# Plain passes in units of 8 tiles with 4 buffers, attention gathers in a ring of 3, and the last run of a tile in a fixed row

### What is the reference?

```python
agg0 = segment_sum(gelu(bn(x[dst]) @ W1 + b1), src) / count               # L0: mean over neighbours
x = layernorm(x + gelu(bn(concat([x, agg0])) @ W2 + b2))
msg = relu(concat([x[src], edge_mlp(edge_attr, weight)]) @ Wn1 + bn1) @ Wn2 + bn2
x = layernorm(x + segment_sum(msg, dst) + x)                              # L1: messages
h = relu(gcn(x, W1, b1)); x = layernorm(x + relu(gcn(h, W2, b2) + x))     # L2: two plain passes
ex = exp(score(q[src], k[dst], edge_type) - segment_max(score)[dst])      # L3: attention
alpha = ex / (segment_sum(ex, dst)[dst] + 1e-10)
x = layernorm(x + segment_sum(alpha * v[src], dst) @ Wout + bout)
# gcn(y, W, b) = segment_sum((y @ W)[src] * dinv[src] * dinv[dst], dst) + b, with self loops
```

### What was edited?

A row of the one-hot product is fixed: its column 127 is no longer rank 127 but `in_last`, which marks the edges of a tile's last run. So row 127 of every tile in `runs` holds the sum of the last run (once more, beside its place by rank), and the borders load these 1,568 rows with one plain DMA instead of 14 indirect ones. The messages fill that column in the same way, with small copies on VectorE. The plain passes take the units of 8 tiles and the four buffers of the messages. Attention keeps halves of 16 tiles, but has three buffers of gathered rows and of indices, and its loop body covers six halves (16 trips and two halves behind).

```diff
@@ setup @@
-    src_T = sb("src_T", [128, NT + 2 * HB], I32)
+    src_T = sb("src_T", [128, NT + 3 * HB], I32)
-    last_row = sb("last_row", [BP, BC], I32)
+    in_last = sb("in_last", [128, NT])
+            ch.link(nc.vector.tensor_tensor(in_last[:, :], rank_T[:, :], rank_bc[:, :], ALU.is_equal))
+            ch.link(nc.vector.scalar_tensor_tensor(in_last[:, :], rank_T[:, :], 0.0, in_last[:, :], ALU.is_ge, ALU.mult))
...
@@ edge_pass @@
-        got = sb(name + "_got", [TE, 2, HB, F], at=buf)
-        onehot = sb(name + "_onehot", [TE, 2, HB, TE], at=buf)
+        got = sb(name + "_got", [TE, 4, UT, F], at=buf)
+        onehot = sb(name + "_onehot", [TE, 4, UT, TE], at=buf)
         sums = sb(name + "_sums", [TE, 2, HB, F], at=buf)
+        idx4 = sb(name + "_idx", [TE, 4, UT], I32, at=buf)
+        rank4 = sb(name + "_rank", [TE, 4, UT], at=buf)
...
                 with pool.Fori(0, NPASS) as i:
-                    for s in range(2):
-                        pool.wait_ge(idx_ready[s].sem, idx_ready[s].at(i + 1))
+                    for v in range(4):
+                        pool.wait_ge(idx_ready[v].sem, idx_ready[v].at(i + 1))
                         pool.sem_inc(pause.sem, 1)
-                        for t in range(HB):
-                            if t == HB // 2:
-                                pool.sem_inc(pause.sem, 1)
-                            nc.gpsimd.indirect_dma_start(got[:, s, t, :], None, tab_in, bass.IndirectOffsetOnAxis(
-                                ap=idx_buf[:, s, t:t + 1], axis=0)).then_inc(gathered[s].sem, 16)
+                        for t in range(UT):
+                            nc.gpsimd.indirect_dma_start(got[:, v, t, :], None, tab_in, bass.IndirectOffsetOnAxis(
+                                ap=idx4[:, v, t:t + 1], axis=0)).then_inc(gathered[v].sem, 16)
             @block.vector
             def _(dve):
-                with dve.Fori(0, NPASS) as i:
-                    for s in range(2):
-                        dve.wait_ge(sums_ready[s].sem, sums_ready[s].at(4 * i))
-                        dve.sem_inc(pause.sem, 1)
-                        nc.vector.tensor_copy(idx_buf[:, s, :], src_T[:, halves(i, s)]).then_inc(idx_ready[s].sem, 1)
-                        nc.vector.tensor_copy(rank_buf[:, s, :], rank_T[:, halves(i, s)]).then_inc(dve_chain.sem, 1)
-                        dve.wait_ge(dve_chain.sem, dve_chain.at(2 * i + s + 1))
-                        for t in range(HB):
-                            ins = nc.vector.tensor_scalar(onehot[:, s, t, :], iota_run[:, :], rank_buf[:, s, t:t + 1],
-                                                          None, ALU.is_equal)
-                        ins.then_inc(onehot_ready[s].sem, 1)
+                def unit(i, v):
+                    n = 4 * i + v
+                    wait(dve, sums_ready[0], 2 * n - 6)
+                    dve.sem_inc(pause.sem, 1)
+                    tiles = bass.ds(n * UT, UT)
+                    nc.vector.tensor_copy(idx4[:, v, :], src_T[:, tiles]).then_inc(idx_ready[v].sem, 1)
+                    nc.vector.tensor_copy(onehot[:, v, :, TE - 1], in_last[:, tiles])
+                    nc.vector.tensor_copy(rank4[:, v, :], rank_T[:, tiles]).then_inc(dve_chain.sem, 1)
+                    dve.wait_ge(dve_chain.sem, dve_chain.at(n + 1))
+                    for t in range(UT):
+                        ins = nc.vector.tensor_scalar(onehot[:, v, t, 0:TE - 1], iota_run[:, 0:TE - 1], rank4[:, v, t:t + 1],
+                                                      None, ALU.is_equal)
+                    ins.then_inc(onehot_ready[0].sem, 1)
+                for v in range(4):
+                    unit(0, v)
+                with dve.Fori(1, NPASS) as i:
+                    for v in range(4):
+                        unit(i, v)
             @block.tensor
             def _(pe):
-                with pe.Fori(0, NPASS) as i:
-                    for s in range(2):
-                        pe.wait_ge(onehot_ready[s].sem, onehot_ready[s].at(i + 1))
-                        pe.wait_ge(gathered[s].sem, gathered[s].at(16 * HB * (i + 1)))
-                        pe.wait_ge(evacuated[s].sem, evacuated[s].at(4 * i))
-                        for t in range(HB):
-                            b = bank(4 * s + t // 4)
-                            ins = nc.tensor.matmul(b[:, (t % 4) * F:(t % 4 + 1) * F], onehot[:, s, t, :], got[:, s, t, :],
-                                                   start=True, stop=True)
-                            if t % 4 == 3:
-                                ins.then_inc(sums_ready[s].sem, 1)
+                def unit(i, v):
+                    n = 4 * i + v
+                    pe.wait_ge(onehot_ready[0].sem, onehot_ready[0].at(n + 1))
+                    pe.wait_ge(gathered[v].sem, gathered[v].at(16 * UT * (i + 1)))
+                    wait(pe, evacuated[0], 2 * n - 6)
+                    for t in range(UT):
+                        ins = nc.tensor.matmul(bank(2 * v + t // 4)[:, (t % 4) * F:(t % 4 + 1) * F], onehot[:, v, t, :],
+                                               got[:, v, t, :], start=True, stop=True)
+                        if t % 4 == 3:
+                            ins.then_inc(sums_ready[0].sem, 1)
+                for v in range(4):
+                    unit(0, v)
+                with pe.Fori(1, NPASS) as i:
+                    for v in range(4):
+                        unit(i, v)
...
@@ border_pass (B1, B2, B3) @@
+        last_rows = runs[(TE - 1) * NT:TE * NT, :].rearrange("(c p) f -> p c f", p=BP)
-            @block.gpsimd
-            def _(pool):
-                for k in range(BC):
-                    nc.gpsimd.indirect_dma_start(lasts[:, k, :], None, runs, bass.IndirectOffsetOnAxis(
-                        ap=last_row[:, k:k + 1], axis=0)).then_inc(gathered[0].sem, 16)
+                sp.dma_start(lasts[:, :, :], last_rows).then_inc(window_in[0].sem, 16)
                 sp.dma_start(firsts[:, :, :], first_rows).then_inc(loaded[0].sem, 16)
...
-                pe.wait_ge(gathered[0].sem, gathered[0].at(16 * BC))
+                pe.wait_ge(window_in[0].sem, window_in[0].at(16))
...
@@ message_pass, vector @@
+                        nc.vector.tensor_copy(last4[:, (u // 2 - 1) % 4, :], in_last[:, bass.ds(unit * UT, UT)])
...
+                        nc.vector.tensor_copy(onehot[:, r, :, TE - 1], last4[:, r // 2, (r % 2) * GT:(r % 2 + 1) * GT])
                         for t in range(GT):
-                            ins = nc.vector.tensor_scalar(onehot[:, r, t, :], iota_run[:, :],
+                            ins = nc.vector.tensor_scalar(onehot[:, r, t, 0:TE - 1], iota_run[:, 0:TE - 1],
                                                           rank4[:, r // 2, (r % 2) * GT + t:(r % 2) * GT + t + 1], None, ALU.is_equal)
...
@@ attention_pass @@
-        got = sb("a_got", [TE, 2, HB, TW], at=buf)
+        got = sb("a_got", [TE, 3, HB, TW], at=buf)
+        idx3 = sb("a_idx", [TE, 3, HB], I32, at=buf)
...
-        numbers = bank(2)[:, 0:TE]
+        numbers = bank(2)[:, 0:TE - 1]
+        TRIPS = 2 * NPASS // 6
+        def drive(eng, half):
+            with eng.Fori(0, TRIPS) as i:
+                for u in range(6):
+                    half(6 * i + u, u, 2 * i + u // 3, 3 * i + u // 2)
+            for u in range(2 * NPASS - 6 * TRIPS):
+                half(6 * TRIPS + u, u, 2 * TRIPS, 3 * TRIPS)
         with nc.Block() as block:
             @block.gpsimd
             def _(pool):
-                with pool.Fori(0, NPASS) as i:
-                    for s in range(2):
-                        pool.wait_ge(idx_ready[s].sem, idx_ready[s].at(i + 1))
-                        pool.sem_inc(pause.sem, 1)
-                        for t in range(HB):
-                            if t == HB // 2:
-                                pool.sem_inc(pause.sem, 1)
-                            nc.gpsimd.indirect_dma_start(got[:, s, t, :], None, table3, bass.IndirectOffsetOnAxis(
-                                ap=idx_buf[:, s, t:t + 1], axis=0)).then_inc(gathered[s].sem, 16)
+                def half(n, u, lap3, lap2):
+                    g = u % 3
+                    pool.wait_ge(idx_ready[g].sem, idx_ready[g].at(lap3 + 1))
+                    pool.sem_inc(pause.sem, 1)
+                    for t in range(HB):
+                        nc.gpsimd.indirect_dma_start(got[:, g, t, :], None, table3, bass.IndirectOffsetOnAxis(
+                            ap=idx3[:, g, t:t + 1], axis=0)).then_inc(gathered[g].sem, 16)
+                drive(pool, half)
...
+                for g in range(3):
+                    nc.vector.tensor_copy(idx3[:, g, :], src_T[:, g * HB:(g + 1) * HB]).then_inc(idx_ready[g].sem, 1)
+                def half(n, u, lap3, lap2):
+                    s, g = u % 2, u % 3
+                    tiles = bass.ds(n * HB, HB)
+                    ch = Chain(dve, dve_chain, PER, n)
+                    dve.wait_ge(sums_ready[s].sem, sums_ready[s].at(8 * lap2))
```

(177 more changed lines are left out.)

51 lines of the change are left out of this document (removed).

### Where does the old version spend its time?

The page is one execution under the profiler, slowest core; times in us unless marked ns, Lnnn a source line. Parts: engine busy times, 40 slices in busy tenths (PEclk is TensorE's granted clock), DMA queues, the critical chain, the costliest instruction groups (busy, mean ns, idle before and its releaser), DMA issues. The chain is left out here.

```text
span 12826.5 us, 133823 instructions
## 1 busy us (share of the span) xinstructions
PE 5379.1 (42%) x30532; PEld 4276.7 (33%) x30532; DVE 4496.4 (35%) x14208; ACT 2971.9 (23%) x5419; POOL 9146.6 (71%) x8648
## 2 busy tenths in 40 slices
PE   0233333333379999974322332322222323333333
PEld 0233233322255555543222222322222323323332
DVE  4233333333365555543111111211111333333334
ACT  4111111111255444432111110111111112222223
POOL 3588888888637777766777776777777657777773
PEclk6666666666689999986666666666666556666665
DMA  4455555555654444443333334333333433333333
GB/s 150 99 71 70 72 72 72 70 72 72 106 150 133 133 133 133 133 130 108 101 104 104 104 101 113 98 104 104 102 103 104 130 67 115 112 114 115 112 115 79
DMA packets 1282147, 1339.69 MB, mean 104 GB/s; under 512 B 407323, under 2 KB 1113665, under 8 KB 1231888
## 3 DMA queue, kind: packets, MB, share of 16 engines
q0 software_dynamic: 452864, 579.24, 23.7%
q1 hardware_dynamic: 681952, 690.23, 16.7%
q10 hardware_dynamic: 147248, 69.27, 2.2%
HBM read 711.82 MB, written 626.20 MB: 104 GB/s over the span
## 5 line engine op out<-in xcount | busy, mean ns | idle before, releaser
L1232 POOL DMA_INDIRECT E_got<-table,idx_buf x3136 | 2978.1, 950 | 1069.1 <-issue 972.9
L1483 POOL DMA_INDIRECT acc<-to_add,idx_buf x1568 | 2438.0, 1555 | 499.7 <-issue 251.2
L1260 PE MATMUL ps<-E_got,E_onehot 128*128 128x128 f32 x6272 | 1169.5, 372 | 2843.7 <-DMA E_got<-table,idx_buf 2843.7
L1260 PEld LDWEIGHTS ps<-E_got,E_onehot 128*128 128x128 f32 x6272 | 1133.2, 284 | 2880.2 <-issue 2880.2
L1675 POOL DMA_INDIRECT m_got<-table,idx x1568 | 1480.6, 944 | 735.9 <-issue 475.8
L2004 POOL DMA_INDIRECT a_got<-table,idx_buf x1568 | 1482.0, 945 | 578.2 <-issue 510.7
L1273 ACT ACTIVATE E_sums<-ps 128x512 f32<-128x512 f32 x784 | 468.1, 597 | 3552.5 <-PE ps L1260 3552.5
L1242 DVE COPY idx_buf<-src_T 128x16 int32 x196 | 40.8, 208 | 3218.1 <-PE ps L1260 3210.2
L1418 PE MATMUL ps<-same,s_onehot 128*128 128x128 bf16 x1568 | 224.3, 293 | 1373.4 <-ACT counts L1447 1373.4
L2089 PE MATMUL ps<-a_msg,a_onehot 128*128 128x136 f32 x3136 | 625.5, 375 | 353.6 <-DVE a_msg L2054 305.9
L1447 ACT ACTIVATE counts<-ps 128x512 f32<-128x512 f32 x392 | 233.8, 596 | 2268.8 <-DMA acc<-to_add,idx_buf 2066.5
(11 more groups left out here) (377 smaller groups left out, 10417.3 us busy)
## 6 DMA issues: line engine op xcount, KB each, us to landing
runs<-E_sums SPq DMA_DIRECT2D x196, 1024.0 KB
runs<-a_sums SPq DMA_DIRECT2D x98, 1088.0 KB
runs<-m_sums SPq DMA_DIRECT2D x98, 1024.0 KB
rows_in<-by_run ACTq DMA_DIRECT2D x800, 64.0 KB
rows_in<-by_run SPq DMA_DIRECT2D x784, 64.0 KB
E_got<-table,idx_buf POOLq DMA_INDIRECT x3136
ea<-edge_attr SPq DMA_DIRECT2D x97, 512.0 KB
L_parts<-acc SPq DMA_DIRECT2D x56, 462.0 KB
```

Source lines behind the costliest of these rows:

```text
L1232: nc.gpsimd.indirect_dma_start(got[:, s, t, :], None, tab_in, bass.IndirectOffsetOnAxis(ap=idx_buf[:, s, t:t + 1], axis=0)).then_inc(gathe ...
L1260: ins = nc.tensor.matmul(b[:, (t % 4) * F:(t % 4 + 1) * F], onehot[:, s, t, :], got[:, s, t, :], start=True, stop=True)
L1483: nc.gpsimd.indirect_dma_start(acc[k], bass.IndirectOffsetOnAxis(ap=idx_buf[:, s, t:t + 1], axis=0), to_add[:, s, t, :], None, compute_op= ...
```

### How long did it take before?

| | |
|---|---|
| time, median of 3 | 12825.86 us (12822.05 to 12829.69) |
| the profiled execution's own time | 12828.25 us |
| span of the profile | 12826.5 us |
| GpSimd busy | 9146.6 us (71%), 8648 instructions |
| TensorE busy, VectorE busy, ScalarE busy | 5379.1 (42%), 4496.4 (35%), 2971.9 us (23%) |
| granted TensorE clock, mean | 0.684 of full speed |
| software DMA queue (the gathers and scatters) | 452864 packets, 579.24 MB, 23.7% of 16 engines' span |

### What was expected?

The prediction took GpSimd's back-to-back gathers to bound the changed passes, with the borders also on the path. From 12826 us it took 45 for pauses and 44 for borders: 12737 us, range 12690 to 12805, 8 times in 10.

### Did it help?

The kernel now needs 1.0% less time.

The kernel with the change takes 12693.99 us (median of 4, 12690.01 to 12699.65) against 12826.23 us before (median of 4, 12822.05 to 12829.69): a ratio of 0.9897, 95% interval 0.988 to 0.9915, or 132 us less. The span of the profile falls from 12826.5 to 12697.9 us.

What follows compares the result with a forecast made beforehand.

Steps and rivals of the forecast that it cites:

- GpSimd sets the end of the passes: Plain passes and attention: GpSimd issues gathers back to back, 1.25 us for each of 1,568 tiles, whatever the number of buffers.
- Long pauses of GpSimd between two gathers: Two plain passes and attention: pauses beyond 0.305 us each lose 89 us; about half was counted on to go, 45 us.
- The cause, which the prediction left open: Pauses in plain passes and attention: profile names no cause; messages, with units of 8 and four buffers, show none over 0.3 us.
- The borders: Four borders between stages, all on the path: a plain load of last runs saves 11 us each, 44 us in all.
- The additions on VectorE stay hidden: VectorE: added copies and one-hots of 127 columns lie beside GpSimd's queue and should stay hidden.
- The strongest other side: Attention's longer loop stalls GpSimd some 4.4 us at each of 16 trips, messages slow as much: 12870 us; slower given 0.05.

Runs made afterwards that it cites:

- E2: Not a follow-up run: one of the kernel's two plain passes; from first gather to last it fell from 1988.7 to 1968.2 us with the change.
- E3: Not a follow-up run, and not named in the short version: the other plain pass; from first gather to last it fell from 1989.7 to 1968.0 us.

### Why was the prediction right, and which term was too small?

The change made the kernel 132 us faster, 12693.99 us. The prediction said 12737 us within 12690 to 12805: the right side, and inside the range by 4 us. It rested on two sums.

- **GpSimd sets the end of the passes, 1.25 us a gather whatever the buffers.** Right. After the change a pass of 1,568 gathers takes 1959 to 1968 us from the first to the last, 1.25 us each, and the busy time of one is 951 ns against 950.
- **Long pauses of GpSimd between two gathers, 89 us in the two plain passes and attention beyond the usual gap of 0.3 us, of which half would go: 45 us.** This term was mis-sized. There were 39 pauses, 13 in each of the three passes, and all of them went; removing them alone gave 88.8 us (12735.09 against 12823.87 us). The sum of the pauses had been read rightly from the waits; halving it was a guess, for want of a cause. Without the halving the prediction's own terms give 12826 - 89 - 44 = 12693 us. That the halved sum still fell inside the range is owed to the range's width.
- **The cause, which the prediction left open: the semaphores the gathers count on.** Its only hint was the messages, which have no pauses: it named their units and buffers, and not their four semaphores. Main cause of the outcome: before, the plain passes and attention gathered on two semaphores in turn; the change brought four and three. With the kernel before and only that edited (four semaphores, old buffers and halves), the pauses went and 88.8 us with them. With the changed kernel put on two semaphores, buffers and ring kept, the pauses came back at gathers 113, 225, 337 of a pass (numbered from 0), and the gain fell from 132.2 to 36.8 us (12787.07 us). The buffers and units, which the title of the change names, are worth some 9 us by themselves: with two buffers and halves put back on four semaphores it took 12701.12 us, 122.8 us less than before against 132.2, and the difference is not clear of the noise.
- **Why two semaphores pause.** The pauses fit a rule: room for 113 gathers, freed up to and including the last gather of the semaphore used longest ago, which has to have landed. With two in turn, at gather 113 that is gather 111, just issued; with four it is 95, issued over 20 us before. With 8 extra gathers on the first semaphore the rule moves the first pause from 113 to 217 and keeps the distance of 112, and there they were. In the kernel before, all 39 pauses end 1.58 to 1.68 us after TensorE or VectorE has seen that gather's half land, however long the pause. No record shows the freeing itself. Why it takes these 1.6 to 1.7 us more, and why the count starts anew at the first gather of each pass, stays unexplained.
- **The borders, 11 us each and 44 us in all.** Right: the changed kernel with the indirect loads put back took 12737.41 us, 46 us of the gain. In B3, the border behind the second plain pass, the step from the first load to the transpose fell from 18.4 to 6.1 us, in attention's border from 20.1 to 11.0.
- **The additions on VectorE stay hidden.** Nearly right. One-hots of 127 columns take 301 ns against 299 in the plain passes and 321 against 308 in the messages, and there, with 588 copies more, GpSimd still has no pause over 0.3 us. But with old halves and four semaphores a plain pass took 1965.2 us without column 127 and 1969.7 with it: 4.5 us each. It lies in the gathers that run beside VectorE's one-hots: they took 978 ns without and 999 ns with the column, and 944 where VectorE did nothing. Why was not followed. Two operations that mark the last runs also came into the setup, 3.6 us of VectorE, and the kernel's first gather starts 2.2 us later.
- **The strongest other side, stalls by the longer attention loop and slower messages, 12870 us.** Nothing of it: no pause over 0.3 us in attention or the messages. Nor does its sum come out: 16 stalls of 4.4 us, as much again in the messages and 44 us less for the borders make 12923 us.

The Trainium skill, "DMA: Bandwidth & Descriptors", section "SWDGE vs HWDGE vs iDMA", says that GpSimd appends the descriptors of its DMAs to rings in a carveout of SBUF, which the DMA engines drain. Pauses after 113 gathers would fit rings of limited room, but no run here shows that it is the room of these rings that ends.

### What carries over to other kernels?

Where GpSimd issues gathers back to back and the profile shows pauses that nothing releases, count the gathers between them: here a fixed distance of 112 pointed to the semaphores they count on. Try three or four semaphores in turn, so that the one used longest ago is done when GpSimd comes back to it; here that is one edited line with its waits in each pass, and gave 88.8 of the 132 us. And before crediting buffers with a gain, put the semaphores back alone: a change of buffering often brings both.

### What did the runs show of the hardware?

- With two semaphores in turn, in runs of 8 or of 16 gathers, 113 gathers of 128 rows, 512 or 576 bytes a row, are issued in a pass before GpSimd first pauses, and then it pauses every 112. With four semaphores in runs of 8, or three in runs of 16, it doesn't. A pause is about 2.1 us long in the plain passes and 2.3 to 4.4 us in attention, of which 0.3 us is the usual gap.
- A gather is a little slower beside VectorE's one-hots: in the plain passes before, the gathers that overlapped nothing of VectorE took 944 ns on average, and those that overlapped its one-hot instructions alone 980.
- A gather's record ends well before its data are there: in E2 the last of a half ended at 6038.72 us, and TensorE started on the half at 6040.42. The Trainium skill, "Perfetto Trace Analysis", section "DMA Instruction — SWDGE (GPSIMD)", says that the record ends when the descriptors are written; this trace agrees in that the record ends 1.7 us ahead of the first use of the data.
- Fed in units of 8, TensorE was granted a lower clock in the plain passes: 0.58 of full speed on average in E2 against 0.62 before (the levels are 1.2 and 2.4 GHz), and its matmuls took 427 ns each instead of 372. With the halves of 16 put back in the changed kernel it was 0.63 and 373 ns. The pass didn't get longer by it: E2 took 1968.2 us with units of 8 and 1969.7 with halves.
